# Row maxima of two heads in one VectorE instruction, in a pipelined attention

## What was changed

In the VectorE block, `maxima` took one head with each instruction: it waited for that head's product and then reduced one bank (128 partitions x 512 elements to 128 x 2). Now it takes the heads in pairs: it waits for the products of both, reduces two neighbouring banks in one instruction (128 x 1024 to 128 x 4), and then raises the semaphore `t_mxd` by two. Nothing else is changed, the waits of TensorE on `t_mxd` included.

```diff
                 def maxima(b, g):
 
-                    for j in range(HJ):
+                    for j in (0, 2):
                         h = g * HJ + j
-                        dve.wait_ge(s["t_mx"], (b + l * B) * H + h + 1)
-                        V.tensor_reduce(nmax[:, :, h, ONE], ps[:, BS + j, :].rearrange("p (l t) -> p l t", l=LT),
-                                        AX.X, ALU.max, negate=True).then_inc(s["t_mxd"], 1)
+                        dve.wait_ge(s["t_mx"], (b + l * B) * H + h + 2)
+                        V.tensor_reduce(nmax[:, :, h:h + 2, ONE], ps[:, BS + j:BS + j + 2, :].rearrange("p j (l t) -> p l j t", l=LT),
+                                        AX.X, ALU.max, negate=True).then_inc(s["t_mxd"], 2)
```

## The computation

```python
def _attention(h, W_qkv, b_qkv, W_proj, b_proj):
    b, l, c = h.shape
    qkv = h @ W_qkv + b_qkv
    qkv = qkv.reshape(b, l, 3, H, D)
    q, k, v = (qkv[:, :, 0], qkv[:, :, 1], qkv[:, :, 2])
    scale = D ** (-0.5)
    scores = jnp.einsum('blhd,bmhd->bhlm', q * scale, k)
    attn = jax.nn.softmax(scores, axis=-1)
    o = jnp.einsum('bhlm,bmhd->blhd', attn, v).reshape(b, l, c)
    return o @ W_proj + b_proj
```

## The kernel as it stood

| | |
|---|---|
| time, median of 3 | 2146.15 us (2140.58 to 2146.58) |
| the profiled execution's own time | 2136.28 us |
| its span | 2134.3 us |
| TensorE busy | 1830.8 us (86%) |
| VectorE busy | 1292.8 us (61%) |
| ScalarE busy | 857.0 us (40%) |
| TensorE in the chain that ended last | 72% |
| VectorE in that chain | 13% |
| the maxima (L1010) in that chain | 3% |

### Profiler output for the unedited kernel

How to read it: one execution, slowest core, us unless ns; L and a number is a source line. 1 busy time by engine, 2 the same in 40 slices (tenths; PEclk the granted TensorE clock), 3 DMA queues, 4 the chain that set the end, 5 groups by cost and what they waited for, 6 DMA issues and landing times.

```text
span 2134.3 us, 35036 instructions
## 1 busy us (share of the span) xinstructions
PE 1830.8 (86%) x12604; PEld 1401.8 (66%) x12604; DVE 1292.8 (61%) x3840; ACT 857.0 (40%) x1699; POOL 212.1 (10%) x176
## 2 busy tenths in 40 slices
PE   4468777688988889989988899889979999999997
PEld 2144544456666578866665788666657979889797
DVE  3676777436666556566565565565654686776764
ACT  3211111124444456244444562444444544544542
POOL 1000000010000000100000001000000332233232
PEclk8555555589999999999998999899999999999999
DMA  4411000001000020010000200010000333233230
GB/s 129 94 40 38 2 1 0 1 3 38 23 7 7 4 35 11 9 34 27 7 7 4 34 12 15 25 35 7 6 5 12 109 105 110 81 102 111 97 100 23
DMA packets 76120, 80.38 MB, mean 38 GB/s; under 512 B 39380, under 2 KB 66690, under 8 KB 75994
## 3 DMA queue, kind: packets, MB, share of 16 engines
q1 hardware_dynamic: 73114, 69.20, 11.8%
q0 software_dynamic: 2880, 9.44, 1.7%
HBM read 76.04 MB, written 2.53 MB: 37 GB/s over the span
## 4 chain that ended last, share of the span: by engine, by line
PE 72%; DVE 13%; issue 7%; ACT 4%; SPq 2%; DMA 1%; DVEq 1%; POOL 0%; POOLq 0%; ACTq 0%
PE ps L1420 13%; PE ps L1643 5%; PE ps L1645 5%; PE ps L1644 5%; PE ps L1490 5%; PE ps L1475 4%; PE ps L1412 4%; PE ps L1632 3%; PE ps L1633 3%; PE ps L1634 3%; PE ps L1430 3%; DVE nmax L1010 3%; PE ps L1210 2%; PE ps L1445 2%; SPq L312 2%
## 5 line engine op out<-in xcount | busy, mean ns | idle before, releaser
L1010 DVE TENSOR_REDUCE nmax<-ps 128x2 f32<-128x512 f32 x384 | 238.6, 685 | 141.5 <-PE ps L1445 141.5
L610 ACT ACTIVATE g<-ps,b_sb 128x512 f32<-128x512 f32 x216 | 149.0, 690 | 309.1 <-PE ps L1635 282.2
L1643 PE MATMUL ps<-w2h,mid_h 128*128 128x288 f32 x864 | 259.2, 300 | 0.0
L1117 DVE TENSOR_TENSOR mid_l<-g,mid_h 128x512 fp32r<-128x512 f32 x216 | 187.9, 884 | 115.6 <-ACT mid_h L611 112.1
L1644 PE MATMUL ps<-w2l,mid_h 128*128 128x288 f32 x864 | 256.5, 297 | 0.0
L1645 PE MATMUL ps<-w2h,mid_l 128*128 128x288 f32 x864 | 256.0, 296 | 0.0
L540 ACT ACTIVATE p_t<-ps 128x512 f32<-128x512 f32 x384 | 198.2, 602 | 107.1 <-PE ps L1475 107.1
L1490 PE MATMUL ps<-p_t,v_sb 128*32 128x256 f32 x1536 | 107.3, 397 | 86.0 <-DVE nmax L1010 54.7
L1632 PE MATMUL ps<-h_hi,w1h 128*128 128x512 f32 x432 | 175.5, 406 | 4.2 <-ACT mid_h L611 3.3
L1633 PE MATMUL ps<-h_lo,w1h 128*128 128x512 f32 x432 | 172.1, 398 | 0.0
L1634 PE MATMUL ps<-h_hi,w1l 128*128 128x512 f32 x432 | 171.5, 397 | 0.0
(11 more groups left out here) (275 smaller groups left out, 3332.4 us busy)
## 6 DMA issues: line engine op xcount, KB each, us to landing
wraw<-in_L_cond_w_dram SPq DMA_DIRECT2D x17, 1296.0 KB, 6.4
wraw<-in_L_cond_w_dram SPq DMA_DIRECT2D x17, 1152.0 KB, 5.6
wraw<-in_L_cond_w_dram SPq DMA_DIRECT2D x51, 144.0 KB, 5.8
gate<-mods_scratch POOLq DMA_DIRECT2D x48, 144.0 KB, 3.3
x_sb<-in_x_dram SPq DMA_DIRECT2D x1, 2304.0 KB, 22.6
out_dram<-x_sb POOLq DMA_DIRECT2D x4, 576.0 KB, 5.3
early_sb<-in_L_cond_W_dram SPq DMA_DIRECT2D x1, 2268.0 KB
early_sb<-in_L_cond_W_ada_dram SPq DMA_DIRECT2D x1, 1944.0 KB, 17.2
```

The source lines that it names most:

```text
L610: act.activation(g32[:, m % GRING, :], ps[:, 2 + m % 3, :], ACT.Gelu_apprx_tanh, bias=bias, scale=1.0)
L1010: V.tensor_reduce(nmax[:, :, h, ONE], ps[:, BS + j, :].rearrange("p (l t) -> p l t", l=LT), AX.X, ALU.max, negate=True).then_inc(s["t_mxd" ...
L1117: V.tensor_tensor(mid_l[:, m, :], g32[:, m % GRING, :], mid_h[:, m, :], ALU.subtract).then_inc(s["m_lo"], 1)
L1643: pe.matmul(out, mid_h[:, m, ii], w2h[:, m, :], start=(m == 0), stop=False)
```

## On the chip

Run time went up by 2.9%.

The kernel became slower: 2201.06 us (2198.05 to 2211.87, four runs) against 2143.64 us (2140.58 to 2146.58, four runs), a ratio of 1.0292 with a 95% interval of 1.0261 to 1.0323. The kernel before was run 23 times more beside the experiments, with a median of 2135.98 us, and one of these runs, of 3488.77 us at a granted clock of 1.0, is left out of the ratios as a slow one; the others took 2129.40 to 2146.17 us. The profiled executions have spans of 2201.1 and 2134.3 us, a difference of 66.8 us.

A forecast was written before the change was run, and what follows sets the result against it. TensorE was taken to set the pace. A release 0.53 us later costs 33 us over 63 waits, 45 us over 84, 50 us with 0.06 us more for the second product; it took +42 us: 2188 us, range 2174 to 2200 us.

The forecast's parts named there:

- The place and the mechanism: TensorE before each group's values: it sets the pace, idles 0.87 us for the first maximum, and would be released 0.53 us later.
- The exponentials: ScalarE: said to hide little; opposing case, their later end hides the longer reduction, about 2140 us (faster 0.04, within 0.3% 0.05).
- The length of a pair: VectorE's reduction of 1024 elements: 685 ns plus 512 more elements at 1.04 ns each, estimated at 1.22 us.
- VectorE's saving: VectorE's four reductions, 2.49 us, become two pairs, about 2.36 us: 0.13 us a group saved, off the path.
- How many waits: TensorE's values wait for a maximum in 84 groups, 63 put down to it outright: 33 us with 63, 45 with 84.
- The second head's product: Before the first paired reduction: waiting for this too adds a few hundredths, 0.06 us a group, making 50 us with all 84.

The follow-up runs named there:

- run 23: Not a label but a count: the kernel before, unchanged, was run 23 times more beside the experiments, with a median of 2135.98 us.

## Review

### Why the prediction was right in its cause and short in its size

The main cause: TensorE's values may begin when the first head's maximum has been taken from PSUM, and with pairs that maximum comes out of an instruction of 1.22 us instead of 0.685 us. TensorE waits for it in 84 groups, in sum 125.2 us instead of 71.7 us. This was shown without any merged instruction: with four single reductions as before and the values waiting for the second one, the kernel took 2202.80 us, 1.0316 times the kernel before (1.0275 to 1.0357). The other way round, with the first two heads single and only the last two paired, it took 0.9987 times (0.9964 to 1.0011). So the later release is enough for the loss, and without it no cost of the merged instruction can be told.

The prediction gave 2188 us, with a range of 2174 to 2200 us, and the time was 2201.06 us. What failed are terms of its sum, all on the same side: it charged 42 us for waits that cost 53.5 us, and it put nothing for TensorE's granted clock. The waits alone would have given 2143.64 + 53.5 = 2197.1 us, inside the range.

Point by point:

- **The place and the mechanism** (TensorE sets the pace and stands before the values; the delay passes on undiminished): right. The idle time before the values went from 0.87 to 1.50 us, and in 68 of the 84 groups the kernel after fell a further 0.58 to 0.64 us behind; in 15 of the other 16 one of the two kernels had the lower clock. The exponentials, for which the values also wait, hid nothing, as they were over at least 1.27 us before the values in each of the 84 groups before the change.
- **The length of a pair**, estimated at 1.22 us from the single reduction and a longer VectorE operation of another kind: right, 1.217 us (median). The Trainium skill, page "VectorE: DVE Perf Modes", section "The TRN2 errata — SBUF-src ops pay a fixed extra latency per instruction", prices a PSUM-to-SBUF operation at 120 cycles plus one for each element at 0.96 GHz; an estimate from it is 1.19 us, 2% under the trace.
- **VectorE's saving is worth nothing, as nobody waits for the fourth maximum**: right. VectorE's busy time fell by 13.2 us (1292.8 to 1279.6) and the time did not follow; with only the last two heads paired the ratio was 0.9987, and its interval includes 1.
- **How many waits**: this is a step that failed. The prediction knew that there are 84 such groups, but gave only part of them the full price, since 63 waits were put down to the maximum by name, and it took +42 us from between 33 and 50. The other 21 stood in the same table of TensorE's waits as "issue", 17.0 us in 21 times; they were the same wait, and grew to 31.0 us. For all 84 the longer reduction alone is 44.8 us, more than the whole 42 us.
- **The second head's product**, "a few hundredths", 0.06 us at most: the term was too small. The first reduction begins 0.10 us later after the last product, 8.7 us in all. With four single reductions of which the first and third waited for two products, 0.034 us of that appeared. The other 0.068 us go with a separate semaphore instruction that waits in front of the merged reduction: in the kernel before, single reductions with such an instruction in front (18 of 84) started 0.072 us later than those without.
- **The granted clock** was not in the sum, and this is the term that took the time over the range's upper end. In the stretches where two batch elements are interleaved (in each layer from the first values to those of the last batch element, 706.1 us in all before and 773.5 us after) TensorE spent 72.9 us at 1.2 GHz after and 34.1 us before, and there the instructions besides the waits took 13.9 us more; at the upper level the same matmuls lasted as long as before (the values 383 ns each), at the lower level 632 to 633 ns. With all four heads in one instruction the waits grew by 148.8 us, but the kernel took 2485.70 us: 522.6 us at 1.2 GHz, and 197.7 us lost besides the waits. The Trainium skill describes such a thing on its page "TensorE: Matmul & The Clock Gate", section "A second HAM failure mode: psum-queue depth-cycling", where in another kernel a TensorE that is often idle for a short time swings between the two levels. These traces agree: in the three stretches the lower level was granted 5 times before, 13 times after and 81 times with all four heads in one instruction, where the wait before the values was 2.64 us in the median.

The sum for the profiled executions is 44.8 + 8.7 + 13.9 = 67.4 us against 66.8 us of difference between the spans. Between the medians it is 57.4 us, which leaves 4 us for the clock beside the 53.5 us of waits; this term varies from run to run. Of the four runs after, the slowest (2211.87 us) has a granted clock of 0.869, the others 0.874 to 0.875; but the kernel before, too, took 2129.40 to 2146.17 us in 22 runs, with granted clocks from 0.883 down to 0.872. A clock term of 4 to 14 us is as closely as it can be told for the pairs; with four single reductions and the values waiting for the second, it was 8.4 us in the trace and 16.5 us between the medians. What decides in which group the clock falls stays open, and so does whether a kernel with the same waits at a full clock would keep only the 53.5 us.

### What to carry to other kernels

When instructions are merged, ask who waits for the first result, not what the merged ones cost in sum: here the sum fell by 0.13 us a group and the first release came 0.63 us later. If merging is wanted, leave the result that another engine stands waiting for in an instruction of its own and merge the ones behind it; in this kernel neither a cost nor a gain of that could be told. And price an added wait on TensorE for every time it recurs, also where the profile calls it "issue". Allow for the granted clock besides, which in these kernels fell out of proportion to the wait.

### What the runs showed of the hardware

- The four matmuls that end a group's products end within 0.012 us of each other in the median, the first two within 0.002 us, but the trace records their four increments of one semaphore 0.034 us apart. A reduction that waits for one of them starts 0.027 us after the last product, one that waits for two 0.061 us after it: 0.025 us after its increment in both cases. The Trainium skill, page "TensorE: Matmul & The Clock Gate", section "The cost: per-tile semaphore tail", says that the increments of matmuls running side by side are made one after the other, some 26 ns each. These traces agree that they come one after the other, with a larger step.
- A reduction with a separate semaphore instruction in front starts about 0.07 us later than one that carries its wait: 0.099 against 0.027 us with one bank and one product (18 and 66 groups of the kernel before). The merged reductions all have one, and they start at 0.129 us for two banks and 0.199 us for four. With 0.034 us for each further product this leaves 0.068 and 0.070 us, as with a single bank.
- The time at the lower clock level grew out of proportion to the wait. In stretches of the same work it was 34.1 us with waits of 0.87 us, 72.9 us with waits of 1.5 us and 522.6 us with waits of 2.6 us, each in one traced execution.
